# The order of ScalarE and VectorE in the seven steps in which scans and tokens overlap

**Profiler page.** How to read it: one execution, slowest core, us unless ns; L and a number is a source line. 1 busy time by engine, 2 the same in 40 slices (tenths; PEclk the granted TensorE clock), 3 DMA queues, 4 the chain that set the end, 5 groups by cost and what they waited for, 6 DMA issues and landing times. The chain is left out here.

```text
span 4332.5 us, 30277 instructions
## 1 busy us (share of the span) xinstructions
PE 2940.0 (68%) x9220; PEld 1488.6 (34%) x9220; DVE 3027.5 (70%) x4723; ACT 1553.3 (36%) x2238; POOL 1345.7 (31%) x1414
## 2 busy tenths in 40 slices
PE   6888897999999998998657235545554553554019
PEld 2333343343444443433234122322232332322019
DVE  8999668787888786987664546655654664665575
ACT  2222235444445454445453123323222322332117
POOL 0000000000000000001111577777777777777600
PEclk8888998999999999999768567666776776776559
DMA  4211322454545454548556212111111211111237
GB/s 152 76 64 54 112 93 79 128 176 140 174 150 172 141 179 139 187 143 272 168 178 225 33 29 51 37 37 44 47 37 44 47 37 40 31 18 18 23 134 287
DMA packets 341083, 454.19 MB, mean 105 GB/s; under 512 B 82749, under 2 KB 256712, under 8 KB 332090
## 3 DMA queue, kind: packets, MB, share of 16 engines
q1 hardware_dynamic: 289290, 389.20, 27.8%
q0 software_dynamic: 51632, 63.07, 7.7%
HBM read 340.70 MB, written 111.42 MB: 104 GB/s over the span
## 5 line engine op out<-in xcount | busy, mean ns | idle before, releaser
L1481 POOL DMA_INDIRECT got<-scratch_tab,src_at x1280 | 1224.0, 956 | 390.3 <-issue 378.7
L687 PE MATMUL in_ps<-tokens,w_in 128*128 128x512 f32 x2048 | 937.1, 610 | 4.4 <-issue 4.4
L1435 PE MATMUL hid_ps<-tokens,w 128*128 128x512 f32 x512 | 321.7, 762 | 823.0 <-ACT hid L1663 800.9
L614 POOL MEMSET tokens<- 1x128 int32 x1 | 0.2, 195 | 1923.0 <-DVE tokens L1069 1923.0
L687 PEld LDWEIGHTS in_ps<-tokens,w_in 128*128 128x128 f32 x2048 | 393.7, 196 | 484.8 <-issue 484.8
L704 PE MATMUL out_ps<-w_out,act 128*128 128x512 f32 x1024 | 478.8, 611 | 1.7 <-DMA w_out<-in_m_WoutT 1.7
L1068 DVE TENSOR_TENSOR tokens<-tokens 128x1024 f32<-128x1024 f32 x380 | 465.0, 1224 | 9.1 <-ACT tokens L852 8.0
L1069 DVE TENSOR_TENSOR tokens<-tokens 128x1024 f32<-128x1024 f32 x380 | 464.6, 1223 | 0.0
L1435 PEld LDWEIGHTS hid_ps<-tokens,w 128*128 128x128 f32 x512 | 111.4, 241 | 919.4 <-ACT hid L1663 810.7
L1588 DVE TENSOR_TENSOR hold<-by_value,is_loop 128x256 f32<-128x256 f32 x20 | 8.5, 426 | 581.7 <-ACT by_value L1674 581.7
L1674 ACT ACTIVATE by_value<-got 128x1536 f32<-128x1536 f32 x20 | 80.5, 4027 | 733.5 <-DMA got<-scratch_tab,src_at 733.5
(11 more groups left out here) (270 smaller groups left out, 4086.3 us busy)
## 6 DMA issues: line engine op xcount, KB each, us to landing
w_out<-in_m_WoutT SPq DMA_DIRECT2D x256, 512.0 KB, 4.6
w_in<-in_m_WinT SPq DMA_DIRECT2D x128, 512.0 KB, 4.0
scratch_y<-ys SPq DMA_DIRECT2D x25, 1024.0 KB, 4.0
got<-scratch_tab,src_at POOLq DMA_INDIRECT x1280, 2.4
tokens<-scratch_xt SPq DMA_DIRECT2D x8, 2048.0 KB, 9.4
scratch_sz<-zst SPq DMA_DIRECT2D x64, 256.0 KB, 5.0
gz<-scratch_sz SPq DMA_DIRECT2D x64, 256.0 KB, 5.0
tokens<-scratch_y SPq DMA_DIRECT2D x16, 1024.0 KB, 8.4
```

The costliest lines, as they stand in the source:

```text
L687: last = t_.matmul(in_ps[:, z, :], w_in[:, n % WIN, k, :], xT[:, s % 2, k, :], start=(k == 0), stop=(k == KC - 1))
L1435: last = t.matmul(hid_ps[:, f], w1[:, e, f * P:(f + 1) * P], tokens[:, g * QW:(g + 1) * QW], start=True, stop=True)
L1481: g.indirect_dma_start(got[:, y, t, :], None, tab_d[:, :], bass.IndirectOffsetOnAxis(ap=src_at[:, y, t:t + 1], axis=0))\
```

**Old kernel.**

- median of 3 runs: 4333.23 us
- the profiled execution, its own time: 4334.45 us
- its span: 4332.5 us
- mean granted TensorE clock: 0.812
- busy: TensorE, VectorE, ScalarE, GpSimd: 2940.0, 3027.5, 1553.3, 1345.7 us

**Modification.** In steps 67 to 73 (`t > TOK_AT and j <= NJ`) ScalarE gets an order of its own: the decays of the unit before at the head, then `tokens_copy(·, 0)` and `tokens_root`, then `softplus`, `tokens_normal`, `logarithm`, `put_out` of an image whose number divides by four, `tokens_copy(·, 1)` and the other `put_out`. In VectorE's loop `tokens_second` moves from behind the scan into it, ahead of its wait for the decays; that holds for all steps, so in step 66 too, where ScalarE keeps its order. Where there is no scan, it stands where it stood.

```diff
@@ ScalarE, loop over steps, after root((t, 0))
+                    if t > TOK_AT and j <= NJ:
+                        decay(j - 1)
+                        tokens_copy(t - TOK_AT - 1, 0)
+                        root((t, 1))
+                        tokens_root(t - TOK_AT)
+                        if j < NJ:
+                            softplus(j)
+                        tokens_normal(t - TOK_AT)
+                        if j < NJ:
+                            logarithm(j)
+                        if t in outs_at and outs_at[t] % 4 == 0:
+                            put_out(outs_at[t])
+                        tokens_copy(t - TOK_AT - 1, 1)
+                        if outs_at.get(t, 0) % 4:
+                            put_out(outs_at[t])
+                        root((t, 2))
+                        continue
@@ VectorE, scan
-                def scan(j):
+                def scan(j, token):
...
                         kb(v.tensor_tensor(h0, dtu[x], bc[:, 0, :], ALU.mult))
+                        tokens_second(token)
                         v.wait_ge(s_dec, j + 1)
...
                         v.tensor_tensor(u, h0, gz[:, x, :], ALU.mult).then_inc(s_y, 1)
+                    else:
+                        tokens_second(token)
@@ VectorE, loop over steps
                     tokens_first(t - TOK_AT)
-                    scan(t - SCAN_AT - 1)
-                    tokens_second(t - TOK_AT)
+                    scan(t - SCAN_AT - 1, t - TOK_AT)
```

**Forecast.** Bound: a chain through the engines from one step's second tokens_copy to the next's, none being full. Saved 38.8 us, less 2.1 of handovers and 1.5 of late weights, makes 35: forecast 4298 us, range 4290 to 4312.

**Outcome.** Change in run time: -0.64%.

| | before | after |
|---|---|---|
| median | 4333.32 us (6 runs, 4331.99 to 4341.05) | 4306.87 us (6 runs, 4302.83 to 4311.63) |
| the profiled execution, its own time | 4334.45 us | 4303.11 us |
| its span | 4332.5 us | 4301.2 us |
| mean granted TensorE clock | 0.812 | 0.814 |

The ratio is 0.9936 [0.9923, 0.9949]: 26.5 us (0.64%) faster, inside the range, where 35 was forecast. The stretch that the change touches, from softplus of unit 57 in step 66 to the end of step 73, went from 183.2 us (2103.30 to 2286.46) to 153.6 (2100.83 to 2254.47), 29.5 less. What lies outside moved too: the stretch began 2.5 us earlier in this execution, steps 74 to 83 took 1.4 longer, the later stages 0.6 less.

What follows compares the result with a forecast made beforehand.

Steps and rivals of the forecast that it cites:

- the chain as summed: Main case: decays and scan leave the chain between tokens_copies, giving 4291 to 4307 us; chance 0.78.
- stretched multiplications: VectorE multiplications slowed beside GpSimd's add: 4 us more of them would put the main case at its upper edge.
- ScalarE's run of 10.6: Copy, Sqrt load, root, softplus, tokens_normal, Ln, second copy on ScalarE: 0.60 + 1.29 + 0.25 + 3.12 + 2.76 + 1.95 + 0.64 us.
- Steps 69, 71, 72 and 73: Forecast lengths 20.7, 17.35, 23.5 and 14.1 us; step 69 set by norm_second at VectorE's head.
- Steps 66 to 68, and step 70: Steps 66 to 68 together were to save 9.7 us; step 70 was to take 17.35 instead of 22.54.
- Head: Step's start on the chain: table_part, tokens_turn, first Wout pair, first tokens_copy and two handovers, 6.75 us.
- the rival on the clock: TensorE stays at half clock, a full step needing 30.5 us: 12 us slower, 4345; chance 0.04.
- The sign that the prediction named: Granted TensorE clock near 0.5 in steps 68 to 70 was to show the prediction wrong.
- Weights late: Wout loads late in shorter steps 68 to 70: 1.5 us charged; as rival 17 us given back, 4315, chance 0.11.
- The wait added in step 66: Behind tokens_second, VectorE's memset moves from 2107.87 to 2111.7; step_size and decays follow; charged nothing, 3.8 us without cover.
- VectorE in step 68: VectorE ready at 2140.1, before the first copy at 2141.7, so it isn't later.
- The loads: One more ScalarE table load in each of six steps, hidden while waiting for tokens_back: nothing; without that cover 7.7 us.

Runs made afterwards that it cites:

- e8: The changed kernel run again, unaltered, beside other experiments: 4307.47 us (4306.07 to 4310.61), ratio 0.994.
- e10: Changed kernel plus 6 and 5 unread full 128x128 by 512 products on TensorE ahead of table_part in steps 67 and 68: 4301.56 us, ratio 0.9931.
- e4: Changed kernel with the second tokens_copy moved from behind Ln to between softplus and tokens_normal: 4296.32 us, ratio 0.9912.
- e6: Changed kernel plus an unread one-column SiLU (one table load) between decays and first tokens_copy in steps 67 to 72: 4311.46 us, ratio 0.995.
- e7: Changed kernel plus an unread one-column SiLU (one table load) between tokens_root and softplus in steps 67 to 72: 4315.52 us, ratio 0.9957.
- e3: Changed kernel plus 5, 4, 2 and 1 unread 68-row products on TensorE ahead of table_part in steps 67 to 70: 4303.85 us, ratio 0.9928.
- e5: Changed kernel plus 6, 5, 2 and 2 unread full 128x128 products on TensorE ahead of table_part in steps 67 to 70: 4303.52 us, ratio 0.9936.

**Why the prediction was right, and where it was not.**

- **The time: right in its range, 9 us off its number.** 4306.9 lies at the upper edge of what was given to the chain as summed, 4291 to 4307, but mainly for another reason than the one named there (stretched multiplications).
- **The chain and its new order: right.** ScalarE's run of 10.6 measured 10.6; tokens_normal waits for nothing after softplus; the memset no longer waits for decays; step 66 gave 2.7 of 2.8. That both halves are needed (6.6 and 4.1 alone) is what the chain says.
- **Steps 69, 71, 72 and 73: right** to 0.6, with savings of 5.2, 5.4, 6.1 and 6.3 against 5.8, 5.4, 6.3 and 6.4. Steps 72 and 73 were summed with TensorE at half clock, as their windows showed it before. Steps 69 and 71 owe something to luck. Step 71's head was at full clock in this execution; in e8's it was not, and the step took 20.66. Step 69 was set by its slow head (10.75, 2157.12 to 2167.87) and not, as forecast, by norm_second; with the head at full clock (e10) GpSimd's add meets norm_second, which then takes 7.40 and sets the step, only 0.5 shorter.
- **Steps 66 to 68, and step 70: the term that was mis-sized.** "Head: 1.70 + 0.91 + 3.44 + 0.60 and two handovers of 0.05 = 6.75" was taken from heads at full clock. Measured: 10.55 in step 68 (2133.63 to 2144.18) and 10.1 in step 70. Saved were 4.7 instead of 9.7 and 1.85 instead of 5.2: 8.4 us of the 9.3 by which the stretch fell short of 38.8. Some 7.1 of it is the two heads, the rest mostly step 67, where the last statistics let the root start at 2124.96, 1.2 later than forecast once the earlier start is counted.
- **The step of reasoning that failed** stands in the rival on the clock: "at full clock these 15.2 us fill a step of 17.3, so TensorE idles less than before". It idles less in sum, but ahead of table_part, on the chain, where the old order had its 5 us of idling ahead of the second tokens_back, beside the chain, and the third pair end as table_part began. That half clock follows such a piece stood in the trace of before (the 1.09 and 5.70 behind 5.02 us). The rival was all or nothing (three of four steps wholly at half clock, 4345); what came is the middle: a slow head in three steps, the rest at full clock. The sign that the prediction named, a clock near 0.5 in steps 68 to 70, didn't appear (0.79 to 0.84); a mean over a step hides its head, the durations of tokens_turn don't.
- **Weights late: 1.5 forecast, 0.3 measured**, and that with slow heads, which gave the loads time: e10 pays 3.7 in step 70, e4 3.9 (1.74 + 1.53 + 0.59). The rival's 17 us appeared in no run.
- **The wait added in step 66: charged nothing, cost 1.2.** VectorE's queue, pushed back as forecast (the memsets at 2109.31 would be at 2111.8 with the start of before) and then held by the stretched step_size, makes norm_first and the statistics of step 67 late. Without that stretch of 2.5 us norm_first would have been in time. For step 66 the prediction priced step_size and the decays of unit 57, not the norm_first behind them.
- **VectorE in step 68:** "isn't later" holds in the changed kernel. At full clock it would be: table_rows is 1.33 late there in e10.
- **Steps 74 to 83** were to shift as a whole. They took 1.4 longer; step 75 alone 1.7, with a stretch at half clock (last section).
- **The loads: right.** A load within the wait costs nothing (e6), one on the path about what its row says (e7: 1.5 us in steps 67 and 72, its SiLU included). By the Trainium skill, ScalarE: Activation LUTs, section What ACT_TABLE_LOAD costs, with 2.66 us a switch, e7's six would be 16 us, an estimate from the page's figure; e7's 8 by the medians does not agree, nor do the rows (1.28 for the load, and the next instruction 0.01 later). Its rule to do all of one table set before switching (Rules for kernel authors) would have kept the old order; here it holds for loads on the path, not for those within a wait.

The median shows less (26.5) than the profiled execution (31.3 of its own time): that one is among the fastest of its kernel, with step 71's head at full clock.

**What to carry to other kernels.**

When a change shortens a chain, an engine off it gets its idle time in other places even where it gets less of it; for TensorE ask what it did just before each stretch that lies on the chain, and take durations from stretches with the same past. Read a suspected clock from the durations of equal instructions, not from a mean over a step. And before paying to remove a slow stretch, look at what is next in line: of the 7 us of slow heads, some 3 were covering late weights and late table rows, while moving one copy of 0.6 us ahead of tokens_normal and Ln shortened the chain and gave 11 to 12.

**What the runs showed of the hardware that was not expected.**

- TensorE fell to half clock after single pieces of idling of 2 to 5 us between stretches of dense work, and stayed there through tokens_turn and part of a pair, and through most of table_part; the same kernel had step 71's head at full clock in one execution (idle 1.51 us) and at half in another (2.06).
- In e3, twelve products of 68 rows ahead of the heads did not keep the clock (tokens_turn 1.95, one of them after only 0.34 us of idling), in e5 fifteen of 128 rows did (1.07). Count, idling and shape differ together, so the shape alone is not shown to be the cause.
- The length of the idling does not decide by itself. Step 75's first tokens_back, before and then in the changed kernel, comes after the same 2.1 us, once at full and once at half clock:

```profile
2312.77 0.63 PE L760 MATMUL turn_ps<-ident,act 128*128 128x128 f32 x4 [2.12 <-DVE zst L1205]
```

```profile
2281.30 1.04 PE L760 MATMUL turn_ps<-ident,act 128*128 128x128 f32 x4 [2.11 <-DVE zst L1225]
```
